# One decoder layer on one core: the scatters of GpSimd wait for transposed scores, and the stages stand in another order

## The chip, the cores and the metric

The kernel runs on one NeuronCore of a Trainium2 chip. The metric is the device time of one execution in microseconds. The kernel's instructions stand in one queue per engine: TensorE (PE), VectorE (DVE), ScalarE (ACT), GpSimd (POOL) and SyncE (SP, which issues most DMAs). Each queue is worked through in its written order, and the queues are tied together by semaphores alone.

## What is computed

Thirty-two sequences of 128 tokens and 128 channels go through causal self-attention with 16 heads of 8 channels, attention over a context of 128 tokens, and a mixture of eight experts (the best two per token) beside a shared expert, each behind a layer norm and added to its input:

```python
# x, ctx_1024: (32, 128, 128), fp32
q, k = q * f, k * f                                   # rotary factors
att = softmax(where(causal, q @ k.T / sqrt(8), min))  # 16 heads
x = x + (att @ v) @ W_proj.T + b_proj                 # of layernorm(x)
probs = softmax(qp @ kp.T / sqrt(128))                # one head, keys from ctx_1024
x = x + (probs @ vp) @ Wo.T + bo
rw, sel = top_k(softmax(h @ router_w.T), 2)           # h = layernorm(x)
x = x + sum over the two experts of rw * (silu(h @ w_gate) * (h @ w_up)) @ w_down
      + sigmoid(h @ gate_w.T) * shared expert of h
```

## The kernel before

Up to about 330 us the kernel works sequence by sequence (attention, cross-attention, norm, router). Then it runs the shared expert on the first three groups, 71 tiles of 128 token rows through their experts, and the shared expert on the other five groups. Only the first part is touched.

Its order is a table. `ORDER` holds a list of stages (name, ahead, part, which) for each engine. `timeline(engine)` counts a slot number s upward; in each slot it walks the engine's list from top to bottom and runs a stage for sequence b = s + ahead. So a larger ahead runs earlier, and a stage's place in the list sets its place within a slot. Four sequences form a group g; `norm_x`, `turn_x`, `project`, `route` and `ranks` run once for each. Between engines only differences count: adding one to every number of an engine moves nothing.

The stages of sequence b, in the order of its data:

- `project` (once per group, q and k in two 512-wide matmuls, L660; VectorE drains them, L1136).
- `scores` (L677 and masks L684) writes four PSUM banks, four heads in each. VectorE's `row_max` (L1157) takes the row maxima, parts 0 and 1 straight from PSUM, parts 2 and 3 from `s_copy`, into which ACT's `copy` (L945) has moved them.
- `turn_max` (L693) transposes the maxima, once all four parts are there; ACT copies them (L918), and an SP DMA places them as `max_row` (L473).
- `scores_t` computes the transposed scores in the same four banks: it starts from the maxima (four matmuls L702), adds q and k (L706) and masks (L711). ACT's four `exps` (L949) read it and free the banks for the next `scores`.
- `values` (L723), `tall_sums` (L731), `turn_y` (L737) and `attn_out` (L742, VectorE L1178 to L1183) finish self-attention. POOL's `attn_out` (L597) adds a bias into `x1b`.
- `norm_xattn` (L1188), `turn_x2` (L748, L749; ACT's copy `xcT`, L971), `xproject` (L755, L756), `xscores` (L762, VectorE L1201, ACT L984), `turn_xprobs` (L768) and `xout` (L773, VectorE L1211 to L1217, which reads `x1b`) are the cross-attention.
- `norm_ffn` (L1195) writes `xrow`; `turn_ffn` (L779) and `router` (L784, VectorE L1222 to L1225) follow. Per group VectorE's `route` (L1238 to L1263) and `ranks` (PE L790, VectorE L1270 to L1279) work out each token's place with its two experts.
- POOL's `scatter` (L591), two per sequence (k = 0 and 1), writes the 128 rows of `xrow` to these places in DRAM (`xs`). It waits for `routed`, which `ranks` sets. `norm_ffn` may overwrite a part of `xrow` only when the scatters of eight sequences earlier have landed.

The stages that aren't scores share four PSUM banks by the table `BANK`. A stage may fill its bank only when the stage before it in that bank has been drained.

Of the kernel before, what the change touches and what calls it, by code (L numbers as in the profile page):

```python
# [22 lines left out]
B = 32  # L23
# [7 lines left out]
NJ = NH // HJ  # L31
# [25 lines left out]

ORDER = {
    "SP": [
        ("turn_x2", 6, None, None),  # L60
        ("turn_max", 13, None, None),
        ("project", 16, 0, 0),
        ("project", 15, 1, 0),
    ],
    "POOL": [
        ("attn_out", 1, None, None),
        ("scatter", -5, 1, None),
        ("weights", -22, None, None),
        ("norm_x", 10, None, 0),
        ("scatter", -6, 0, None),  # L70
    ],
    "PE": [
        ("turn_x", 2, None, 0),
        ("ranks", -13, None, 0),
        ("xproject", -6, None, None),
        ("project", 1, 0, 0),
        ("project", 1, 1, 0),
        ("turn_max", -2, None, None),
        ("scores", -1, None, None),
        ("xout", -7, None, None),  # L80
        ("turn_x2", -5, None, None),
        ("turn_ffn", -8, None, None),
        ("xscores", -6, None, None),
        ("turn_y", -4, None, None),
        ("values", -3, None, None),
        ("scores_t", -2, None, None),
        ("project_v", 1, None, None),
        ("gate_up", -40, None, None),
        ("router", -8, None, None),
        ("attn_out", -4, None, None),  # L90
        ("tall_sums", -3, None, None),
        ("turn_xprobs", -6, None, None),
    ],
    "ACT": [
        ("turn_max", -3, None, None),
        ("xproject", -7, None, None),
        ("turn_x2", -6, None, None),
        ("copy", -2, 2, None),
        ("copy", -2, 3, None),
        ("turn_ffn", -9, None, None),  # L100
        ("values", -4, None, None),
        ("turn_y", -5, None, None),
        ("route", -13, None, 0),
        ("xscores", -7, None, None),
        ("rstd_ffn", -8, None, None),
        ("exps", -3, 0, None),
        ("project_v", 0, None, None),
        ("exps", -3, 1, None),
        ("exps", -3, 2, None),
        ("turn_xprobs", -7, None, None),  # L110
        ("exps", -3, 3, None),
        ("rstd_xattn", -5, None, None),
        ("split", -28, None, None),
        ("turn_x", 2, None, 0),
        ("weights", -37, None, None),
        ("rstd_x", 3, None, 0),
    ],
    "DVE": [
        ("row_max", 0, 2, None),
        ("xscores", -5, None, None),  # L120
        ("row_max", 0, 3, None),
        ("weights", -36, None, None),
        ("route", -11, None, 0),
        ("split", -33, None, None),
        ("router", -7, None, None),
        ("attn_out", -3, None, None),
        ("tall_sums", -2, None, None),
        ("turn_x", 1, None, 0),
        ("ranks", -11, None, 0),
        ("norm_x_stats", 8, None, 0),  # L130
        ("project", 3, 0, 0),
        ("norm_xattn", -3, None, None),
        ("project", 3, 1, 0),
        ("turn_xprobs", -5, None, None),
        ("norm_ffn", -6, None, None),
        ("row_max", 1, 0, None),
        ("xout", -5, None, None),
        ("row_max", 1, 1, None),
    ],
}  # L140
LATE = {"weights": NJ, "split": 2, "gate_up": 1}
# [19 lines left out]
FIRST_CONSTS = 4  # L161
STORES = 2
W_LOADS = 15
BANK = {"turn_xprobs": 2, "turn_x": 3, "turn_y": 2, "xproject": 0, "attn_out": 3, "values": 0, "xscores": 1, "turn_ffn": 3, "xout": 2, "turn_max": 2, "project_v": 2, "tall_sums": 1, "router": 0, "turn_x2": 0, "ranks": 3, "project": (3, 1)}


def bank_fills():

    count, fill = [0] * len(SLOT), {}
    for item in timeline("PE"):  # L170
        name = item[0]
        if name not in BANK:
            continue
        bank = BANK[name][item[2]] if name == "project" else BANK[name]
        fill[item] = (bank, count[bank])
# [20 lines left out]
def build(nc, x, ctx_in, W_attn, b_attn, W_proj, b_proj, Wk, Wv, bv, Wq, bq, Wo, bo, router_w,  # L196
          w_gate, w_up, w_down, sw_gate, sw_up, sw_down, gate_w, rope, lo_sign, out):
    ctx = ExitStack()
    with ctx:
# [314 lines left out]
        def _(pool):  # L514
            w = Waits(pool)
# [72 lines left out]
            def scatter(b, k):  # L588
                g, u = b // GB, b % GB
                w.ge(routed, g + 1)  # L590
                pool.indirect_dma_start(out=xs, out_offset=bass.IndirectOffsetOnAxis(ap=posu[:, g % 2, k, u:u + 1], axis=0),  # L591
                                        in_=xrow[:, g % 2, k, u, :], in_offset=None).then_inc(scattered[g % 2][u], 16)

# [5 lines left out]
            def weights(n):  # L599
                if n == 0:  # L600
# [3 lines left out]

            w.run("POOL", {"norm_x": norm_x, 
                   "attn_out": attn_out, "scatter": scatter, "weights": weights})

            for i in range(TILES):
# [819 lines left out]
```

## Time and profile before

| | before |
|---|---|
| runs | 505.64, 509.37, 1004.56 us; median 509.37 |
| profiled execution | 506.99 us, its span 505.0 us |
| TensorE, weight loads | busy 438.2 us (87%), 301.2 us (60%) |
| VectorE, ScalarE, GpSimd | 357.0 us (71%), 296.1 us (59%), 202.0 us (40%) |
| mean granted TensorE clock | 0.955 of full speed |
| DMA | mean 69 GB/s |

The span runs from the first to the last instruction, and the execution takes some 2 us more. Busy shares are means over the whole span. One of the three runs stands far above the other two.

### The profile page before, as it was taken

How to read it: one execution, taken by the hardware profiler on the slowest of the kernel's cores; microseconds unless marked ns; L12 is line 12 of the kernel's file. 1: busy time of each engine (PE TensorE's matmuls, PEld its weight loads, DVE VectorE, ACT ScalarE, POOL GpSimd, SP SyncE). 2: the span in 40 equal slices, each digit the busy share in tenths (PEclk: the TensorE clock that was granted, in tenths of full speed). 3: DMA queues.
4: the chain of work that ended last, by engine and by line, in shares of the span. 5: the costliest groups of instructions: out<-in, count | busy, mean ns of one | idle time of the engine just before them, and what ended most of it. 6: DMA issues, size and time to landing. Idle time of an engine off the chain costs nothing. (4 is left out here: it accounts for less than half of the span.)

```text
span 505.0 us, 13724 instructions
## 1 busy us (share of the span) xinstructions
PE 438.2 (87%) x4508; PEld 301.2 (60%) x4508; DVE 357.0 (71%) x1236; ACT 296.1 (59%) x951; POOL 202.0 (40%) x247
## 2 busy tenths in 40 slices
PE   4748899998998998989989977577999999989993
PEld 3313456664655555555555555356788778878873
DVE  5473576778778878776787676886576667756595
ACT  1125678877867778686787766642455545545520
POOL 7510200300803705507308025364366656555480
PEclk9967999999999999998999989669899999999998
DMA  7600001000111110110101014412232323223294
GB/s 196 170 23 23 24 7 45 15 28 30 45 39 45 36 55 24 47 44 29 56 30 50 17 33 124 130 54 76 55 94 78 87 81 90 79 74 86 91 315 125
DMA packets 41604, 34.69 MB, mean 69 GB/s; under 512 B 6464, under 2 KB 36432, under 8 KB 41536
## 3 DMA queue, kind: packets, MB, share of 16 engines
q1 hardware_dynamic: 36478, 24.51, 16.8%
q0 software_dynamic: 4320, 8.99, 5.3%
q8 instruction: 37, 0.61, 0.5%
q10 hardware_dynamic: 738, 0.33, 0.2%
q14 instruction: 31, 0.25, 0.2%
HBM read 17.26 MB, written 12.09 MB: 58 GB/s over the span
## 5 line engine op out<-in xcount | busy, mean ns | idle before, releaser
L591 POOL DMA_INDIRECT xs<-xrow,posu x64 | 65.0, 1015 | 147.3 <-DVE rsum L1279 133.7
L610 POOL DMA_INDIRECT ys<-ctx_t,xload x71 | 68.3, 962 | 57.8 <-ACT ctx_t L1044 55.3
L949 ACT ACTIVATE probs<-ps_scores 128x512 f32<-128x512 f32 x128 | 73.5, 613 | 8.7 <-PE ps_scores L711 7.5
L855 PE MATMUL ps_scores<-wide,xe 128*128 x213 | 68.6, 432 | 0.0
L1157 DVE TENSOR_REDUCE negmax<-ps_scores 128x4 f32<-128x512 f32 x64 | 42.8, 676 | 15.5 <-PE ps_scores L684 15.5
L1362 DVE COPY probs<-ps_shared 128x256 f32<-128x256 f32 x71 | 30.1, 425 | 24.0 <-PE ps_shared L863 23.6
L1034 ACT ACTIVATE xe<-ps_scores 128x128 fp32r<-128x128 f32 x71 | 19.7, 277 | 44.6 <-PE ps_scores L847 44.5
L872 PE MATMUL ps_shared<-wd,probs 128*128 x284 | 44.1, 278 | 0.1
L677 PE MATMUL ps_scores<-wide,qk 32*128 32x512 f32 x256 | 38.4, 671 | 5.8 <-ACT probs L949 4.4
L1157 DVE TENSOR_REDUCE negmax<-s_copy 128x4 f32<-128x512 f32 x64 | 42.8, 676 | 0.1
L1039 ACT ACTIVATE vst<-ps_scores 128x256 f32<-128x256 f32 x71 | 27.2, 383 | 20.4 <-PE ps_scores L855 20.4
L945 ACT ACTIVATE s_copy<-ps_scores 128x512 f32<-128x512 f32 x64 | 34.7, 598 | 7.5 <-PE ps_scores L684 7.5
L872 PEld LDWEIGHTS ps_shared<-wd,probs 128*128 128x128 f32 x284 | 37.2, 191 | 0.8 <-issue 0.5
L855 PEld LDWEIGHTS ps_scores<-wide,xe 128*128 128x128 f32 x213 | 35.9, 193 | 3.0 <-issue 0.2
L723 PE MATMUL ps_shared<-probs,vst 128*32 128x128 f32 x1024 | 35.4, 280 | 0.5 <-ACT xcT L971 0.4
L1356 DVE SCALAR_TENSOR_TENSOR vst<-vst,xload,ps_scores 128x256 f32<-128x256 f32 x71 | 33.5, 472 | 1.2 <-ACT vst L1039 1.2
L706 PE MATMUL ps_scores<-wide,qk 32*128 32x512 f32 x256 | 34.0, 604 | 0.0
L971 ACT ACTIVATE xcT<-ps_shared 128x256 f32<-128x256 f32 x32 | 12.3, 383 | 36.1 <-PE ps_shared L749 35.3
L1351 DVE TENSOR_TENSOR xe<-ps_scores,xe 128x128 fp32r<-128x128 f32 x71 | 20.7, 291 | 16.2 <-ACT xe L1034 12.9
L723 PEld LDWEIGHTS ps_shared<-probs,vst 128*32 128x32 f32 x1024 | 26.6, 112 | 5.0 <-ACT xcT L971 1.5
L847 PE MATMUL ps_scores<-ident,xload 128*128 128x128 f32 x71 | 20.7, 292 | 9.3 <-DMA xload<-xs 9.3
L863 PE MATMUL ps_shared<-ident,vst 128*128 128x128 f32 x142 | 27.3, 275 | 0.5 <-DVE vst L1356 0.5
(219 smaller groups left out, 1032.9 us busy)
## 6 DMA issues: line engine op xcount, KB each, us to landing
xload<-xs SPq DMA_DIRECT2D x71, 66.0 KB, 1.8
wide<-qk SPq DMA_DIRECT2D x64, 64.0 KB, 1.9
wide<-ys SPq DMA_DIRECT2D x8, 512.0 KB, 7.5
ctx_t<-in_ctx SPq DMA_DIRECT2D x32, 64.0 KB, 2.0
out_x<-res SPq DMA_DIRECT2D x8, 256.0 KB, 3.1
ys<-ctx_t,xload POOLq DMA_INDIRECT x71, 2.2
wd<-in_L_ffn_w_down SPq DMA_DIRECT2D x8, 128.0 KB, 3.5
xs<-xrow,posu POOLq DMA_INDIRECT x64, 2.6
```

The source lines that it names most:

```text
L591: pool.indirect_dma_start(out=xs, out_offset=bass.IndirectOffsetOnAxis(ap=posu[:, g % 2, k, u:u + 1], axis=0), in_=xrow[:, g % 2, k, u, :] ...
L610: pool.indirect_dma_start(out=ys, out_offset=bass.IndirectOffsetOnAxis(ap=xload_i[:, i % XL, C + 1:C + 2], axis=0), in_=ybuf[:, i % 4, :], ...
L677: pe.matmul(bank[j][:], qk[r, g % 2, 0, ts], k_heads[r, g % 2, :, ts], start=True, stop=True)
L706: pe.matmul(bank[j][:], qk[r, g % 2, 1, ts], q_heads[r, g % 2, :, ts], start=False, stop=True)
L723: mm = pe.matmul(bank[VW * i:VW * (i + 1), j * T:(j + 1) * T], vst[:, b % 4, h, :], probs[:, b % 2, h, :], start=True, stop=True, skip_gro ...
L855: mm = pe.matmul(PS[i % 2][:], a[:, i % 4, :], m[:, bass.ds(e, 1), :].rearrange("p a f -> p (a f)"), start=(r == 0), stop=(r == 2))
L872: mm = pe.matmul(PM[i % 2][:, 0:C], xhT[:, i % 3, f * 128:(f + 1) * 128], wd[:, bass.ds(e, 1), f, :].rearrange("p a c -> p (a c)"), start= ...
L945: act.activation(s_copy[:, j - 2, :], SC[score_bank(("scores", b), j)][:], ACT.Copy).then_inc(copied, 1)
L949: act.activation(probs[:, b % 2, j * HJ:(j + 1) * HJ, :].rearrange("p a t -> p (a t)"), SC[score_bank(("scores_t", b), j)][:], ACT.Exp)\
L1157: dve.reduce_max(negmax[:, b % 2, j * HJ:(j + 1) * HJ], part.rearrange("p (i t) -> p i t", i=HJ), axis=AX.X, negate=True).then_inc(maxed, 1)
L1356: dve.scalar_tensor_tensor(out=xh[:, i % 3, :], in0=xsilu[:, i % 3, :], scalar=xload[:, i % XL, C:C + 1], in1=PS[i % 2][:, FF:2 * FF], op0 ...
L1362: dve.tensor_copy(xhT[:, i % 3, :], PM[2 + i % 2][:, 0:FF]).then_inc(xe_hT, 1)
```

## The change

The diff has three parts. Only the first is a new instruction.

```diff
             def scatter(b, k):
                 g, u = b // GB, b % GB
                 w.ge(routed, g + 1)
+                w.ge(scored_t, NJ * min(B, b + 12 - k))
                 pool.indirect_dma_start(out=xs, ...
-BANK = {... "turn_x2": 0, ...}
+BANK = {... "turn_x2": 3, ...}
 ORDER = {
     "POOL": [
-        ("attn_out", 1, None, None),
-        ("scatter", -5, 1, None),
-        ("weights", -22, None, None),
-        ("norm_x", 10, None, 0),
-        ("scatter", -6, 0, None),
+        ("scatter", -16, 1, None),
+        ("norm_x", 4, None, 0),
+        ("scatter", -14, 0, None),
+        ("weights", -35, None, None),
+        ("attn_out", -5, None, None),
     ],
```

`scored_t` counts the transposed score banks, four per sequence. So scatter(b, 0) waits until `scores_t` of sequence b + 11 is through, scatter(b, 1) until that of b + 10. `turn_x2` moves from shared bank 0 to bank 3. The rest of the diff writes all five lists anew. Much of that only turns a list round, with each number one lower; what really changes place is shown here.

On VectorE, from the cross-attention maximum on, the order in a cycle without group stages was:

```order
L1201 TENSOR_REDUCE xneg<-ps_shared 128x1
L1157 TENSOR_REDUCE negmax<-s_copy 128x4
L1222 MAX mx<-ps_shared 128x8
L1223 COPY glog<-ps_shared 128x1
L1225 MAX_INDEX ix<-mx,ps_shared 128x8
L1178 TENSOR_TENSOR x<-ps_shared,res 128x128
L1180 BN_STATS st<-x 128x6
L1183 BN_AGGR mv<-st 128x2
L1163 RECIPROCAL ysum<-ps_shared 128x16
L1166 TENSOR_TENSOR yn<-ps_shared,ysum 128x128
L1188 TENSOR_SCALAR xn<-x,mv,rs 128x128
```

In the changed kernel, where every line number in this part is one higher, it is:

```order
L1202 TENSOR_REDUCE xneg<-ps_shared1 128x1
L1223 MAX mx8<-ps_shared0 128x8
L1224 COPY glog<-ps_shared0 128x1
L1226 MAX_INDEX ix8<-mx8,ps_shared0 128x8
L1179 TENSOR_TENSOR x1<-ps_shared3,res 128x128
L1181 BN_STATS st2<-x1 128x6
L1184 BN_AGGR mv2<-st2 128x2
L1196 TENSOR_SCALAR xrow<-res,mv3,rs3 128x128
L1158 TENSOR_REDUCE negmax<-s_copy 128x4 x2
L1164 RECIPROCAL ysum<-ps_shared1 128x16
L1167 TENSOR_TENSOR yn<-ps_shared1,ysum 128x128
L1189 TENSOR_SCALAR xn2<-x1,mv2,rs2 128x128
```

The two maxima from `s_copy` (`row_max`, parts 2 and 3) moved from in front of the router's MAX to behind `attn_out` and `norm_ffn` (the write of `xrow`). `norm_ffn` itself stood further down, after `xinv`, and moved ahead. The maxima of parts 0 and 1, which had `xout` between them, now stand together ahead of it.

On TensorE, between `scores` and `scores_t`, before:

```order
L773 MATMUL ps_shared2<-cm,xprobsT 128x128
L748 MATMUL ps_shared0<-ident,xn2 128x128
L749 MATMUL ps_shared0<-ident,ctx_t 128x128
L779 MATMUL ps_shared3<-ident,xrow 128x128
L762 MATMUL ps_shared1<-xcT,qa 128x128
L737 MATMUL ps_shared2<-ident,yn 128x128
L723 MATMUL ps_shared0<-probs,vst 32x128 x16
L702 MATMUL ps_scores0<-max_row,one_row4 128x512
```

and of the change, with what each waits for:

```order
L774 MATMUL ps_shared2<-cm,xprobsT 128x128 [waits bank_drained2]
L749 MATMUL ps_shared3<-ident,xn2 128x128 [waits ctx_loaded1,xn2_ready,bank_drained3]
L750 MATMUL ps_shared3<-ident,ctx_t 128x128
L763 MATMUL ps_shared1<-xcT,qa 128x128 [waits bank_drained0,bank_drained1]
L724 MATMUL ps_shared0<-probs,vst 32x128 x16
L780 MATMUL ps_shared3<-ident,xrow 128x128 [waits xn3_ready,bank_drained3]
L738 MATMUL ps_shared2<-ident,yn 128x128 [waits bank_drained2]
L703 MATMUL ps_scores0<-max_row,one_row4 128x512 [waits max_placed,maxed,copied]
```

`values` (L723, now L724) moved ahead of `turn_ffn` and `turn_y`. `turn_x2` now fills bank 3, which `turn_ffn` fills next. The order from `router` to `turn_max` stayed, but for `turn_x`, which moved from ahead of `xproject` to behind it, and for the second projection, which now stands behind `turn_max`. On ACT the two `copy` stages moved ahead of the copy to `xcT`.

On POOL, around the first scatters of a group, before:

```order
L597 TENSOR_TENSOR x1b<-x,bias 128x128 [waits bank_drained2,bank_drained3]
L591 DMA xs<-xrow,posu 34688x132 [waits routed]
L591 DMA xs<-xrow,posu 34688x132
L597 TENSOR_TENSOR x1b<-x,bias 128x128 [waits bank_drained2,bank_drained3]
L591 DMA xs<-xrow,posu 34688x132
L527 TENSOR_TENSOR xn<-res,mv 128x512 [waits x_rstd]
```

and of the change:

```order
L592 DMA xs<-xrow,posu 34688x132 [waits scored_t]
L598 TENSOR_TENSOR x1b<-x,bias 128x128 [waits bank_drained2,bank_drained3]
L592 DMA xs<-xrow,posu 34688x132
L592 DMA xs<-xrow,posu 34688x132 [waits scored_t,routed]
L598 TENSOR_TENSOR x1b<-x,bias 128x128 [waits bank_drained2,bank_drained3]
L592 DMA xs<-xrow,posu 34688x132
```

scatter(b, 1) stood behind `attn_out(b+6)` and scatter(b, 0) behind `attn_out(b+7)`. Now they stand behind `attn_out(b+10)` and ahead of `attn_out(b+9)`, so that one of each falls in every cycle.

## Rows read from the trace of the kernel before

**Rows 1.** The page, busy time, share of the span and instructions.

```profile
PE 438.2 (87%) x4508; PEld 301.2 (60%) x4508; DVE 357.0 (71%) x1236; ACT 296.1 (59%) x951; POOL 202.0 (40%) x247
```

**Rows 2.** Five stretches: bounds, length, busy us per engine, PEclk (granted clock), DMA.

```profile
162.11:170.70 8.59, 8.00 (x116) 5.06 (x113) 7.00 (x29) 6.84 (x22) 7.58 (x9) 1.00 0.13 42
214.96:222.94 7.98, 7.60 (x114) 4.71 (x110) 5.59 (x21) 6.36 (x21) 0.00 (x0) 1.00 0.13 44
222.94:233.57 10.63, 9.47 (x115) 5.30 (x112) 8.73 (x44) 7.11 (x24) 3.37 (x4) 0.84 0.12 35
241.55:250.69 9.14, 9.08 (x117) 5.32 (x114) 6.92 (x23) 6.47 (x21) 2.53 (x4) 1.00 0.14 47
258.67:267.99 9.32, 7.99 (x116) 4.74 (x113) 8.63 (x44) 7.15 (x23) 2.23 (x3) 1.00 0.12 39
```

**Rows 3.** Line L702: duration ns min/median/max, first and last start us.

```profile
L702 PE MATMUL ps_scores<-max_row,one_row x128: 464/498/792, 36.6 to 301.8; 1*128 1x512 f32 x128
```

**Rows 4.** Timeline of TensorE, 214.9 to 223: start, us, line, operation, [idle before].

```profile
214.96 0.50 PE L702 MATMUL ps_scores<-max_row,one_row 1*128 1x512 f32 x4
...
216.94 0.29 PE L784 MATMUL ps_shared<-wrT,x3T 128*128 128x9 f32 x2
...
218.65 0.28 PE L693 MATMUL ps_shared<-ident,negmax 128*16 128x128 f32 x1
...
219.14 1.14 PE L677 MATMUL ps_scores<-wide,qk 32*128 32x512 f32 x8 [0.21 <-ACT probs L949]
...
220.57 0.49 PE L773 MATMUL ps_shared<-cm,xprobsT 128*128 128x128 f32 x2
...
221.66 0.14 PEld L737 LDWEIGHTS ps_shared<-ident,yn 128*128 128x128 f32 x1 [0.25 <-DVE res L1211]
...
222.94 0.19 PEld L702 LDWEIGHTS ps_scores<-max_row,one_row 1*128 1x128 f32 x4 [0.20 <-ACT s_copy L945]
```

**Rows 5.** Timeline of VectorE, 214.9 to 227.

```profile
215.46 0.67 DVE L1157 TENSOR_REDUCE negmax<-s_copy 128x4 f32<-128x512 f32 x1
...
217.27 0.17 DVE L1222 MAX8 mx<-ps_shared 128x8 f32<-128x8 f32 x1 [1.13 <-PE ps_shared L784]
...
217.64 0.27 DVE L1178 TENSOR_TENSOR x<-ps_shared,res 128x128 f32<-128x128 f32 x1
...
218.37 0.23 DVE L1163 RECIPROCAL ysum<-ps_shared 128x16 f32<-128x16 f32 x1
...
222.07 0.66 DVE L1157 TENSOR_REDUCE negmax<-ps_scores 128x4 f32<-128x512 f32 x1
222.65 0.68 DVE L1157 TENSOR_REDUCE negmax<-s_copy 128x4 f32<-128x512 f32 x1
...
226.69 0.17 DVE L1222 MAX8 mx<-ps_shared 128x8 f32<-128x8 f32 x1
```

**Rows 6.** Timeline of ScalarE, 214.9 to 223.

```profile
218.44 0.65 ACT L949 ACTIVATE probs<-ps_scores 128x512 f32<-128x512 f32 x1
...
221.31 0.38 ACT L971 ACTIVATE xcT<-ps_shared 128x256 f32<-128x256 f32 x1 [1.26 <-PE ps_shared L749]
221.59 1.08 ACT L945 ACTIVATE s_copy<-ps_scores 128x512 f32<-128x512 f32 x2
```

**Rows 7.** Waits: who waited for whom, us in total, times, longest.

```profile
POOL xs L591 <- DVE rsum L1279: 133.7, 8, 20.4
...
PEld ps_shared L790 <- DVE x L1178: 7.8, 6, 1.8
...
PE ps_shared L790 <- DVE x L1178: 6.6, 6, 1.5
```

**Rows 8.** Line L1195 (`norm_ffn` on VectorE): duration ns min/median/max.

```profile
L1195 DVE TENSOR_SCALAR xrow<-res,mv,rs x32: 326/329/685, 82.1 to 328.6; 128x128 f32<-128x128 f32 x32
```

**Rows 9.** Timeline of SP's queue near 219.7: the placement of `max_row`.

```profile
219.67 0.59 SPq L473 DMA_DIRECT2D max_row<-max_rows  x1
```

More of the change, by code:

```diff
@@ L59 @@
     "SP": [
[L60 to L63, printed above, removed]
+        ("project", 24, 0, 0),
+        ("turn_max", 22, None, None),
+        ("project", 24, 1, 0),
+        ("turn_x2", 18, None, None),
     ],
     "POOL": [
-        ("attn_out", 1, None, None),
-        ("scatter", -5, 1, None),
-        ("weights", -22, None, None),
-        ("norm_x", 10, None, 0),
-        ("scatter", -6, 0, None),
+        ("scatter", -16, 1, None),
[3 more added lines that the diff above has]
+        ("attn_out", -5, None, None),
     ],
     "PE": [
-        ("turn_x", 2, None, 0),
+        ("scores_t", -3, None, None),
+        ("project_v", 0, None, None),
+        ("router", -9, None, None),
+        ("attn_out", -5, None, None),
+        ("tall_sums", -4, None, None),
+        ("turn_xprobs", -7, None, None),
         ("ranks", -13, None, 0),
@@ L76 @@
         ("project", 1, 0, 0),
+        ("turn_x", 2, None, 0),
+        ("turn_max", -2, None, None),
         ("project", 1, 1, 0),
-        ("turn_max", -2, None, None),
         ("scores", -1, None, None),
@@ L81 @@
         ("turn_x2", -5, None, None),
+        ("xscores", -6, None, None),
+        ("values", -3, None, None),
         ("turn_ffn", -8, None, None),
-        ("xscores", -6, None, None),
         ("turn_y", -4, None, None),
-        ("values", -3, None, None),
-        ("scores_t", -2, None, None),
-        ("project_v", 1, None, None),
         ("gate_up", -40, None, None),
[L89 to L92, printed above, removed]
@@ L93 @@
     ],
     "ACT": [
+        ("xscores", -8, None, None),
+        ("rstd_ffn", -9, None, None),
+        ("exps", -4, 0, None),
+        ("project_v", -1, None, None),
+        ("exps", -4, 1, None),
+        ("exps", -4, 2, None),
+        ("turn_xprobs", -8, None, None),
+        ("exps", -4, 3, None),
+        ("rstd_xattn", -6, None, None),
         ("turn_max", -3, None, None),
+        ("split", -30, None, None),
+        ("turn_x", 1, None, 0),
+        ("weights", -38, None, None),
+        ("rstd_x", 4, None, 0),
@@ L96 @@
         ("xproject", -7, None, None),
[L97 removed]
         ("copy", -2, 2, None),
         ("copy", -2, 3, None),
+        ("turn_x2", -6, None, None),
+        ("values", -4, None, None),
         ("turn_ffn", -9, None, None),
[L101 removed]
         ("turn_y", -5, None, None),
         ("route", -13, None, 0),
[L104 to L116, printed above, removed]
     ],
     "DVE": [
-        ("row_max", 0, 2, None),
+        ("norm_xattn", -4, None, None),
+        ("ranks", -12, None, 0),
+        ("turn_xprobs", -6, None, None),
+        ("project", 2, 1, 0),
@@ L120 @@
+        ("row_max", 0, 0, None),
+        ("row_max", 0, 1, None),
+        ("xout", -6, None, None),
         ("xscores", -5, None, None),
-        ("row_max", 0, 3, None),
+        ("norm_x_stats", 7, None, 0),
         ("weights", -36, None, None),
         ("route", -11, None, 0),
-        ("split", -33, None, None),
         ("router", -7, None, None),
+        ("turn_x", 1, None, 0),
         ("attn_out", -3, None, None),
+        ("norm_ffn", -6, None, None),
+        ("row_max", 0, 2, None),
@@ L127 @@
+        ("row_max", 0, 3, None),
+        ("split", -29, None, None),
         ("tall_sums", -2, None, None),
-        ("turn_x", 1, None, 0),
-        ("ranks", -11, None, 0),
-        ("norm_x_stats", 8, None, 0),
         ("project", 3, 0, 0),
[L132 to L138, printed above, removed]
@@ L163 @@
 W_LOADS = 15
-BANK = {"turn_xprobs": 2, "turn_x": 3, "turn_y": 2, "xproject": 0, "attn_out": 3, "values": 0, "xscores": 1, "turn_ffn": 3, "xout": 2, "turn_max": 2, "project_v": 2, "tall_sums": 1, "router": 0, "turn_x2": 0, "ranks": 3, "project": (3, 1)}
+BANK = {"turn_xprobs": 2, "turn_x": 3, "turn_y": 2, "xproject": 0, "attn_out": 3, "values": 0, "xscores": 1, "turn_ffn": 3, "xout": 2, "turn_max": 2, "project_v": 2, "tall_sums": 1, "router": 0, "turn_x2": 3, "ranks": 3, "project": (3, 1)}
 def bank_fills():
```

## The prediction

> **What bounds the kernel now.** The page's busy line comes first: TensorE is busy for 87% of the span, VectorE 71% [rows 1]. This is a mean over stages, so the next view is the table of stretches. The attention phase repeats one cycle per sequence. I cut it at the first of the four `max_row` matmuls (L702), which open `scores_t`. The first starts at 36.6 us, the last at 301.8 us [rows 3]: 31 cycles in 265.2 us, over half the span. A plain cycle takes 7.98 us, one with the two 512-wide projections 9.14, one with a group's routing 9.32 (10.63 once, at a granted clock of 0.84), one with a late `turn_x` 8.59 [rows 2]. TensorE is busy 7.60 of 7.98 us.
>
> The timeline of a plain cycle (from 214.96) shows what closes the loop. I write +t for us after 214.96. The first router matmul starts at +1.98, `turn_max` at +3.69, `scores` at +4.18, right after ACT's fourth exp (218.44 + 0.65 = +4.13), `xout` at +5.61 and the next `scores_t` at +7.98 [rows 4, 6]. So the first half ends with ACT's exps. `scores` to the next `scores_t` takes 3.80. In it TensorE waits 0.25 us for VectorE's `xout` and 0.20 for ACT's `s_copy` [rows 4].
>
> VectorE has slack there. Its fourth `row_max` of this sequence starts at +0.50 and takes 0.67, so it ends at +1.17, 2.5 us before `turn_max` needs it [rows 4, 5]. VectorE then waits 1.13 us for the router matmul [rows 5].
>
> POOL sits 133.7 us before its scatters, waiting for `ranks` [rows 7]. It looks large, but `x1b`, queued behind, is wanted by `xout` some two cycles later, and no wait of VectorE on `x1b` is among the longest. What it does delay is `norm_x` of groups 5 and 6, hence the 8.59 us cycles.
>
> **The scatter's wait.** Before, POOL issued eight scatters back to back after each `ranks`; now two per sequence. scatter(b, 0) waits for `scores_t` of b+11 and stands before POOL's `attn_out(b+9)`; on TensorE `scores_t(b+11)` stands before `attn_out(b+9)` in the same cycle, so POOL would have waited for the latter's result anyway. scatter(b, 1) waits for b+10, which is through when it is reached. Behind the waiting scatter stand `norm_x` and `x1b`: `x1b(b)` is wanted three cycles later, and `norm_x` now comes ahead of its `turn_x`. `norm_ffn(b)` needs scatter(b-8, 1) landed before it overwrites `xrow`. That is issued in the cycle before, at about +4.5, and has the rest of the cycle for a DMA. After the last `ranks` nine scatters stand in both orders. Cost 0, and the 0.5 to 0.6 us of a late `turn_x` in two cycles come back.
>
> **VectorE's order.** This is the term that counts. `row_max` of heads 8 to 15 (parts 2 and 3) stood before `router`; it now stands behind `router`, `attn_out` and `norm_ffn`. But TensorE's `turn_max` waits for all four parts, and TensorE issues that `router` matmul in the same cycle. So a chain closes: router matmul, VectorE, `turn_max`, `scores`. From rows of the plain cycle:
> - VectorE's router starts at 217.27, +2.31; `attn_out` starts 0.37 later and its three instructions last until 218.37, 0.73 [rows 5]: +3.41.
> - `norm_ffn`: 0.33 [rows 8]: +3.74.
> - first `row_max`: 0.58 from start to start (222.07 to 222.65), second 0.67 to its end [rows 5]: +4.99. I allow 0.05 for the semaphore (ACT's exp ended at 219.09, `scores` began at 219.14) [rows 4, 6].
> - `turn_max` then starts at +5.04 and takes 0.28 [rows 4]: `scores` at +5.32, against +4.18. Cost 1.14 per cycle.
>
> What comes back in the second half: `row_max` 0 and 1 are now adjacent, ACT does its two copies before `xcT` (it idled 1.26 us before it [rows 6]), and `values` no longer stands behind `turn_y`. The 0.25 and 0.20 us waits go, but `turn_ffn` now shares bank 3 with `turn_x2` and must wait until ACT has drained it after the copies. Bounds 0 and 0.45; I take 0.3. The two durations taken to their ends are upper values, so I round 1.14 - 0.3 to **+0.8 per cycle**.
>
> By kind of cycle, leaving out the first two, which have no `attn_out` yet:
> - 15 plain and 6 with projections: the first projection fills the new gap, but the second waits for `tall_sums`, behind the late `row_max`; again +0.8. 21 x 0.8 = 16.8.
> - 6 with routing: there VectorE reached `router` at 226.69, +3.75 [rows 5]. Without the two `row_max` ahead (2 x 0.58) that is +2.6; then 0.37 + 0.73 + 0.33 + 0.58 + 0.67 + 0.05 give `turn_max` at +5.3 and `scores` at +5.6, against 9.32 - 3.80 = +5.5 before. With the 0.3 given back, 0. TensorE already waits for VectorE here [rows 7].
> - 2 with a late `turn_x`: 7.98 + 0.8 - 8.59 = +0.2, 0.4 in all.
>
> `max_row`: issued 219.67, used 222.94, so it needs at most 3.3 us [rows 9, 4]. Afterwards it is issued near +5.9 and wanted near +8.8: close, but not shown to bind. The rest (SP's order, the splits two to four sequences earlier on VectorE, `weights`) lies in queues with slack, 0.
>
> **The clock.** TensorE will idle over 1 us per cycle before `turn_max`. Waits of this size stand before `ranks` now, six of them up to 1.8 us, and one was followed by the stretch at 0.84 [rows 7, 2], which cost 10.63 - 9.32 = 1.31 us. I add one more such stretch, 1.3.
>
> **Sum**: 16.8 + 0 + 0.4 + 1.3 = 18.5 us. The profiled execution took 506.99 us (span 505.0); the runs shown have a median of 509.37, of which one, 1004.56, is far out. 506.99 + 18.5 = **525.5 us**.
>
> **Rivals.**
> - *The clock falls often.* Most cycles gain an idle piece of a microsecond on TensorE, and a slow stretch lengthens the chain in turn. With a third of the 29 cycles hit, 10 x 1.31 = 13.1 instead of 1.3: 537.3. For it: the 0.84 stretch followed such a wait. Against it: five others were not followed by one [rows 7, 2]. The Trainium skill, "TensorE: Matmul & The Clock Gate", section on psum-queue depth-cycling, reports a kernel whose clock kept switching because TensorE idled briefly between groups of matmuls; by it this rival would be likelier than my count.
> - *POOL slows the chain.* A scatter is now issued in every cycle near VectorE's `norm_ffn`, which is on the chain. Its median is 329 ns, its longest 685 [rows 8]. With 0.36 us in each of 29 cycles: +10.4, 535.9. Against it: the median of 32 shows few were hit, with POOL busy beside many. The Trainium skill, "GPSIMD Engine Reference", section Specifications, says that POOL and VectorE share SBUF interfaces and collide when VectorE runs in a 2-port mode; the trace agrees at most in the longest value.
> - *The chain is hidden after all*, if the second `row_max` ends before +3.7, when TensorE reaches `turn_max`. Then only the 0.3 us per cycle counts: 21 x 0.3 = 6.3 and 1.2 from `turn_x`: 499.5, within 2%. It would need VectorE 1.3 us ahead of the rows above.
> - *Faster*: the chain is hidden and each cycle gives back all 0.45, 29 x 0.45 = 13.1 with 1.2: 492.7. It decides only if `turn_max` is not held by VectorE at all and the scores are held by nothing else; ACT's exps at +4.13 speak against it.
>
> **How the numbers follow.** My forecast 0.60, its own range 516 to 534 (21 cycles of 0.55, with the shorter reading of the two durations and all 0.45 given back, are 11.6 and give 518.6, less the same gain in the six routing cycles; 21 of 1.14, nothing given back, are 23.9 and with the rest give 532.6); the clock 0.17; POOL 0.07; hidden 0.12; faster 0.04. The range 511 to 539 holds the first three and a chain that is partly hidden; it leaves out the last two and the top of the clock's case, 2 in 10. By 2%, about what a measurement of this kernel can tell from no change: slower 0.80 (the first three but for the low edge of my own), within 0.16, faster 0.04.
>
> **What would show it.** In the profile of the changed kernel: TensorE's `turn_max` (L694) idle before it, released by VectorE's `negmax`, about 1.1 us in most cycles; the distance between first `max_row` matmuls near 8.8 us in plain cycles and 9.9 with projections, about unchanged with routing; VectorE's wait on the router gone or shorter, its two `s_copy` maxima after `xrow`; ACT's 1.26 us before `xcT` gone; POOL's long wait replaced by short ones. I am wrong if plain cycles stay at 8 us, or if the difference lies outside 53 to 302 us.

## The result, and the profile after

The changed kernel takes 529.18 us (median of 10 runs, 525.81 to 531.2), the kernel before, run beside it, 506.45 us (median of 10; one of them, 1004.56, is the same outlier as ahead of the prediction). The ratio is 1.043, with a 95% interval of 1.039 to 1.046: slower. The profiled execution of the changed kernel took 530.85 us with a span of 529.1, the profiled one of before 506.99 with 505.0. It is these two that are compared below: 23.9 us more.

The busy line of the page hardly moved against [rows 1]. The same work is done in a longer span:

```profile
PE 441.6 (83%) x4508; PEld 303.1 (57%) x4508; DVE 355.5 (67%) x1236; ACT 297.5 (56%) x951; POOL 201.4 (38%) x247
```

So the time is waiting, and the waits name it. These are the waits of the stretch 62 to 320 us, from one answer for each engine (who waited for whom: us in total, times, longest); where a line was met before, before's number is one lower:

```profile
PE ps_shared L694 <- DVE negmax L1158: 32.3, 28, 1.7
PE ps_shared L791 <- DVE x L1179: 1.4, 5, 0.5
...
DVE mx L1223 <- PE ps_shared L785: 37.2, 20, 2.2
...
ACT xcT L972 <- PE ps_shared L750: 1.3, 1, 1.3
...
POOL xs L592 <- PE ps_scores L712: 84.8, 15, 7.9
POOL x1b L598 <- DVE x L1179: 57.1, 12, 8.8
```

The first line is new: 28 times TensorE stands before `turn_max` until VectorE's row maxima are there, 32.3 us in all. In the chain that ended last VectorE's `negmax` (L1158) is now the largest item, 8% of the span. POOL's one long wait for `ranks` [rows 7] has become many of up to 8.8 us, of which more below. VectorE's wait for the router matmul has grown (1.13 us in [rows 5], now up to 2.2): with less to do before it, VectorE comes to it earlier.

This is the timeline of one cycle, cut from the first `max_row` matmul as before (start and duration in us, then line, operation, and in brackets the idle time before and what ended it). It is a plain one but for a `turn_x` on TensorE, which fills 0.4 us of the wait before `turn_max`: the wait is 1.05 us here and 1.5 in the cycles that have none. The length is the same.

```profile
171.39 0.51 PE L703 MATMUL ps_scores<-max_row,one_row 1*128 1x512 f32 x4
...
173.38 0.29 PE L785 MATMUL ps_shared<-wrT,x3T 128*128 128x9 f32 x2
173.70 0.17 DVE L1223 MAX8 mx<-ps_shared 128x8 f32<-128x8 f32 x1 [2.19 <-PE ps_shared L785]
...
174.07 0.27 DVE L1179 TENSOR_TENSOR x<-ps_shared,res 128x128 f32<-128x128 f32 x1
174.81 0.33 DVE L1196 TENSOR_SCALAR xrow<-res,mv,rs 128x128 f32<-128x128 f32 x1
...
175.06 1.27 DVE L1158 TENSOR_REDUCE negmax<-s_copy 128x4 f32<-128x512 f32 x2
176.47 0.27 PE L694 MATMUL ps_shared<-ident,negmax 128*16 128x128 f32 x1 [1.05 <-DVE negmax L1158]
176.67 1.14 PE L678 MATMUL ps_scores<-wide,qk 32*128 32x512 f32 x8
...
180.34 0.50 PE L703 MATMUL ps_scores<-max_row,one_row 1*128 1x512 f32 x4
```

Read it as one lap that crosses engines twice. The router matmul starts at +1.99 and VectorE's MAX at +2.31, as before [rows 4, 5]. Then VectorE does `attn_out`, `norm_ffn` (+3.42) and the two maxima (+3.67 to +4.94), and `turn_max` starts at +5.08, `scores` at +5.28 where it stood at +4.18. From `scores` to the next `scores_t` (the second half, below) it takes 3.67 us, before 3.80. The cycle is 8.95 us, before 7.98.

The stretch from the second `scores_t` to the last took 275.5 us (46.71 to 322.18), before 255.2: 20.3 of the 23.9 us. By kind of cycle, in us:

| cycles | before | after | together |
|---|---|---|---|
| 11 plain | 7.81 to 8.07 | 8.90 to 8.95 | +10.6 |
| 3 early plain ones | 7.37, 7.45, 7.97 | 7.82, 8.05, 8.69 | +1.8 |
| 5 with projections | 9.14 | 10.18 to 10.20 | +5.2 |
| an early one with projections | 8.92 | 9.56 | +0.6 |
| 3 with routing, at full clock | 9.32, 9.32, 9.42 | 9.30, 9.32, 9.32 | -0.1 |
| 2 with a late `turn_x` | 8.59, 8.58 | 8.95, 8.95 | +0.7 |
| 3 touched by a low clock in one of the two: routing, plain, routing | 10.63, 7.98, 9.32 | 9.33, 10.50, 8.95 | +0.9 |
| the last, with routing, clock low in both | 10.00 | 10.60 | +0.6 |

In each kernel the granted clock is low for a piece of two cycles here, one in the middle and the last. These are three stretches of the changed kernel around the first of its two, and its last cycle (bounds, length, busy us of PE, PEld, DVE, ACT, POOL, granted clock, DMA share, GB/s):

```profile
255.15:265.35 10.20, 9.44 (x113) 5.19 (x113) 6.94 (x23) 6.47 (x22) 2.42 (x3) 1.00 0.14 49
265.35:275.85 10.50, 9.01 (x109) 5.84 (x108) 6.91 (x31) 6.56 (x22) 2.42 (x3) 0.84 0.14 46
275.85:284.80 8.95, 7.66 (x113) 4.77 (x113) 7.48 (x34) 7.02 (x24) 2.42 (x3) 1.00 0.08 26
...
311.58:322.18 10.60, 8.40 (x86) 5.34 (x85) 7.73 (x42) 5.77 (x20) 2.41 (x3) 0.74 0.07 22
```

The second is a plain cycle that became 10.50; the third has routing and is short, as VectorE did part of `route` in the slow cycle. In before's last cycle the mean clock was 0.87, here 0.74. The mean granted clock of the whole run is 0.960, before 0.955.

### The profile page after: what moved, and what is told of

Its sections match the earlier page's. It is cut to its first block, busy times and chain, and to the rows that moved or that the text cites. A ratio compares the mean times of both kernels' runs of the same rounds, so it can differ in the third digit from the quotient of the medians.

```text
span 529.1 us, 13725 instructions
## 1 busy us (share of the span) xinstructions
PE 441.6 (83%) x4508; PEld 303.1 (57%) x4508; DVE 355.5 (67%) x1236; ACT 297.5 (56%) x951; POOL 201.4 (38%) x247
## 4 chain that ended last, share of the span: by engine, by line
PE 49%; DVE 20%; DMA 11%; issue 8%; ACT 7%; POOL 2%; SPq 2%; DVEq 0%; ACTq 0%; POOLq 0%
DVE negmax L1158 8%; PE ps_scores L678 6%; PE ps_shared L724 5%; DMA ys<-ctx_t,xload 5%; DMA xload<-xs 5%; PE ps_scores L707 5%; PE ps_scores L856 4%; ACT probs L950 4%; PE ps_shared L661 3%; PE ps_shared L873 2%; PE ps_scores L703 2%; PE ps_shared L774 2%; PE ps_scores L810 2%; PE ps_scores L712 2%; POOL xs L592 2%
## 5 line engine op out<-in xcount | busy, mean ns | idle before, releaser
L1158 DVE TENSOR_REDUCE negmax<-ps_scores 128x4 f32<-128x512 f32 x64 | 41.2, 686 | 26.8 <-PE ps_scores L685 26.8
L598 POOL TENSOR_TENSOR x1b<-x,bias 128x128 f32<-128x128 f32 x32 | 14.7, 460 | 68.9 <-DVE x L1179 68.4
L1158 DVE TENSOR_REDUCE negmax<-s_copy 128x4 f32<-128x512 f32 x64 | 40.6, 675 | 0.0
L694 PE MATMUL ps_shared<-ident,negmax 128*16 128x128 f32 x32 | 9.0, 281 | 37.8 <-DVE negmax L1158 37.8
L724 PE MATMUL ps_shared<-probs,vst 128*32 128x128 f32 x1024 | 36.3, 285 | 0.0
L1223 DVE MAX8 mx<-ps_shared 128x8 f32<-128x8 f32 x32 | 5.5, 173 | 45.2 <-PE ps_shared L785 45.2
```

What stands on the lines that cost most here:

```text
L724: mm = pe.matmul(bank[VW * i:VW * (i + 1), j * T:(j + 1) * T], vst[:, b % 4, h, :], probs[:, b % 2, h, :], start=True, stop=True, skip_gro ...
L1158: dve.reduce_max(negmax[:, b % 2, j * HJ:(j + 1) * HJ], part.rearrange("p (i t) -> p i t", i=HJ), axis=AX.X, negate=True).then_inc(maxed, 1)
```

## Experiments

Every time below is a median of its own runs, and every ratio is to the kernel before, run beside it. Cycle lengths are distances between first `max_row` matmuls, as above.

### Is it the place of the two maxima? (e1, e11)

The changed kernel, with only VectorE's two `row_max` moved back, to a place ahead of the router:

```diff
         ("xscores", -5, None, None),
+        ("row_max", 0, 2, None),
+        ("row_max", 0, 3, None),
         ("norm_x_stats", 7, None, 0),
 ...
         ("norm_ffn", -6, None, None),
-        ("row_max", 0, 2, None),
-        ("row_max", 0, 3, None),
         ("split", -29, None, None),
```

> The changed kernel, with the two maxima from s_copy put back ahead of VectorE's router (behind the cross-attention maximum); all else as changed. Theory (the chain router matmul, VectorE, turn_max sets the first half of a cycle): turn_max no longer waits, scores follow ACT's fourth exp at +4.2 us again, and with the second half of 3.67 us that the changed kernel shows a plain cycle takes about 7.85 us. 21 cycles of 8.94 - 7.85 give 23 us back: about 506 us. Rival (the scatter's wait, or the new orders on TensorE and ScalarE, cost the time): it stays within 3 us of the changed kernel, 526 to 532 us.

Measured: 507.19 us (10 runs), ratio 0.996 (0.992 to 1.000). Plain cycles take 7.85 us, those with projections 9.07. In the timeline of a plain cycle the two maxima now run while TensorE fills the scores, and nothing waits for them:

```profile
175.23 0.50 PE L703 MATMUL ps_scores<-max_row,one_row 1*128 1x512 f32 x4
175.26 1.27 DVE L1158 TENSOR_REDUCE negmax<-s_copy 128x4 f32<-128x512 f32 x2
...
177.54 0.17 DVE L1223 MAX8 mx<-ps_shared 128x8 f32<-128x8 f32 x1 [1.01 <-PE ps_shared L785]
...
178.92 0.28 PE L694 MATMUL ps_shared<-ident,negmax 128*16 128x128 f32 x1
179.41 1.14 PE L678 MATMUL ps_scores<-wide,qk 32*128 32x512 f32 x8 [0.21 <-ACT probs L950]
```

`turn_max` starts at +3.69 here, against +5.08, and `scores` at +4.18, as before the change. So one place in one list carries the whole loss, and everything else in the change (scatters, banks, TensorE's, ScalarE's and POOL's lists, the rest of VectorE's) is worth 0.13 us less per plain cycle. Whether this version beats the kernel before was left open by its interval, so it was run again:

> The kernel with the two maxima back ahead of VectorE's router once more, to place it against the kernel before. Its cycles from the third scores_t to the last add up to 243.9 us against 248.3, but its time after the last scores_t was longer in the one profile. If the cycles count in full, 502 to 504 us, 0.8% faster; if the stretch after them takes it back, within 0.4% of before.

Measured: 505.43 us (12 runs), ratio 0.993 (0.990 to 0.996). The gain is 0.7%, near the 0.8% expected if the cycles count in full. (In microseconds it is above the 502 to 504 expected, but the kernel before took 508.37 beside this run.) In the one profiled execution, 506.15 us, the stretch behind the last `scores_t` took 207.3 us, against 203.2 in the profile of before, which is nearly the 4.3 us that its cycles save; the twelve runs do not show that it always does.

### The same edit on the kernel before (e3)

```diff
     "DVE": [
-        ("row_max", 0, 2, None),
         ("xscores", -5, None, None),
-        ("row_max", 0, 3, None),
 ...
         ("attn_out", -3, None, None),
+        ("row_max", 0, 2, None),
+        ("row_max", 0, 3, None),
         ("tall_sums", -2, None, None),
```

> The kernel before, with one thing changed: the two maxima from s_copy moved from ahead of VectorE's router to behind its attn_out (norm_ffn stays where it was, further down). Theory: turn_max at +2.31 + 0.37 + 0.73 + 0.58 + 0.67 + 0.05 = +4.7, scores at +4.9 against +4.18, so 0.75 us in each of some 21 cycles: +16, about 522 us. Rival (the other parts of the change make the loss): within 2 us of before, 505 to 509 us.

Measured: 528.01 us (4 runs), 20.3 more than before, ratio 1.042 (1.037 to 1.047). The mechanism holds: this alone makes the kernel before as slow as the changed one. The size I expected, 16 us, was 4 us short. Plain cycles came out at 8.79 (+0.81), without `norm_ffn` in the chain, but those with projections at 10.17 (+1.03), and those with a `turn_x` at 9.07 to 9.14 where they took 7.98 to 8.59. So the total comes out like that of the changed kernel partly by chance. In one cycle with projections:

```profile
185.39 1.24 DVE L1157 TENSOR_REDUCE negmax<-s_copy 128x4 f32<-128x512 f32 x2
...
187.18 1.13 PE L660 MATMUL ps_shared<-xT,wqk 128*128 128x512 f32 x2 [0.76 <-DVE yn L1166]
...
188.14 0.27 PE L693 MATMUL ps_shared<-ident,negmax 128*16 128x128 f32 x1
```

The second projection waits until VectorE has drained `tall_sums` (`yn`, L1166), which stands behind the two maxima, and here `turn_max` stands behind that projection.

### How much of the chain is norm_ffn? (e2)

The changed kernel with the two maxima ahead of `norm_ffn`, behind `attn_out`:

```diff
         ("attn_out", -3, None, None),
-        ("norm_ffn", -6, None, None),
         ("row_max", 0, 2, None),
         ("row_max", 0, 3, None),
+        ("norm_ffn", -6, None, None),
```

> The changed kernel, with the two maxima moved one place up only, from behind norm_ffn to between attn_out and norm_ffn. Theory: the chain is shorter by norm_ffn alone, which starts 0.25 us before its successor (174.81 to 175.06) in the profile of the changed kernel; 21 to 27 cycles of 0.25 us give 5 to 7 us back, about 523 us, and turn_max comes 0.25 us earlier in each cycle. Rival (another wait ends just behind the chain, such as the placement of max_row): the time stays at 529 us, and a new wait stands before scores or scores_t.

Measured: 522.02 us (4 runs), ratio 1.029 (1.024 to 1.035); plain cycles 8.67 instead of 8.94, with `turn_max` still waiting for VectorE 28 times, 25.1 us in all. `norm_ffn`, 0.33 us long and 0.25 from its start to that of the maxima, is out of the chain, and that gave 0.27 us per plain cycle: there the chain is a sum in which each member counts. The cycles with projections stayed at 10.18, although `turn_max` comes at +4.81 in them instead of +5.07. What they wait for is the second projection, which stands behind `turn_max` and needs VectorE to have drained `tall_sums` (`yn`), and `yn` stands behind the maxima and `norm_ffn` in both orders.

A rival that this run can't tell is the placement of `max_row` by DMA, since it starts from `turn_max` and moves with it. The cycles with projections can: from `turn_max` to the next `scores_t` they take 5.1 us and plain ones 3.9, and the second half is 3.67 us in both. So `max_row` is not what it waits for.

### Does the second half give anything back? (e5)

The changed kernel with TensorE's `values` behind `turn_ffn` and `turn_y`, as before:

```diff
-        ("values", -3, None, None),
         ("turn_ffn", -8, None, None),
         ("turn_y", -4, None, None),
+        ("values", -3, None, None),
```

> The changed kernel, with TensorE's values put back behind turn_ffn and turn_y, as before; ScalarE's copies stay ahead of xcT and turn_x2 stays in bank 3. The second half (scores to scores_t) gave back 0.13 us, not 0.3: TensorE idles 0.20 us with no releaser ahead of turn_ffn, where it changes from 32-column to full-width matmuls. Theory A (that switch of shape is the loss): one switch fewer, 0.2 us less in each of 29 cycles, about 523 us. Theory B (turn_ffn must wait for ScalarE's xcT, which ends 3.0 us after scores began, and values then follows): values ends later than now by about 0.4 us, 29 cycles, about 540 us.

Measured: 544.36 us (2 runs), ratio 1.074 (1.066 to 1.083), plain cycles 9.70. In every cycle:

```profile
208.87 0.33 PE L780 MATMUL ps_shared<-ident,xrow 128*128 128x128 f32 x1 [0.70 <-ACT xcT L972]
```

`turn_ffn` fills the bank that `turn_x2` has filled, and ScalarE empties it only after its two copies. The 1.08 us of `values` hide this wait in the changed kernel. So `turn_x2`'s new bank and the new place of `values` belong together: the bank without the place costs 0.76 us per cycle.

### The scatter's wait (e7, e4, e8, e10)

First the changed kernel without the new instruction:

```diff
                 w.ge(routed, g + 1)
-                w.ge(scored_t, NJ * min(B, b + 12 - k))
```

> The changed kernel without the scatter's wait on transposed scores; its place in GpSimd's list stays. Theory (GpSimd's place in the list holds the scatter already, the wait adds nothing): 529 us within 2. Rival (scatters issued beside VectorE's chain slow it, or the wait holds x1b): 3 us or more to either side.

Measured: 528.9 us (4 runs), ratio 1.045 (1.039 to 1.051), plain cycles 8.94 as with the wait. The wait that gives the change its name costs nothing that I can see, and its 84.8 us on POOL are only the form that POOL's idle time takes.

Then the reverse: POOL's new list and the wait, on the kernel before.

```diff
     "POOL": [
-        ("attn_out", 1, None, None),
-        ("scatter", -5, 1, None),
-        ("weights", -22, None, None),
-        ("norm_x", 10, None, 0),
-        ("scatter", -6, 0, None),
+        ("scatter", -16, 1, None),
+        ("norm_x", 4, None, 0),
+        ("scatter", -14, 0, None),
+        ("weights", -35, None, None),
+        ("attn_out", -5, None, None),
     ],
 ...
+                w.ge(scored_t, NJ * min(B, b + 12 - k))
```

> The kernel before, with only GpSimd's list of the changed kernel and the scatter's wait on transposed scores. Theory: GpSimd's time is covered in both orders, and norm_x no longer comes late for two cycles: 505 to 507 us, at most 1 us faster than before. Rival (the wait holds back x1b or norm_ffn, or scatters in every cycle disturb other engines): 5 us or more slower, 512 us or above.

Measured: 536.92 us (4 runs), ratio 1.059 (1.050 to 1.067). This was a clear miss, and not by the wait. Four routing cycles took 12.76, 17.38, 17.34 and 17.35 us. Its waits, and the place where one of them ends:

```profile
POOL xn L527 <- ACT rs L927: 93.4, 5, 19.6
...
PE ps_shared L780 <- DVE xrow L1196: 17.7, 4, 5.6
```

```profile
163.55 0.20 ACT L927 ACTIVATE rs<-ln 128x4 f32<-128x4 f32 x1
163.84 1.03 POOL L527 TENSOR_TENSOR xn<-res,mv 128x512 f32<-128x512 f32 x1 [18.33 <-ACT rs L927]
...
171.56 0.45 DVE L1196 TENSOR_SCALAR xrow<-res,mv,rs 128x128 f32<-128x128 f32 x1 [5.41 <-DMA xs<-xrow,posu]
```

`norm_x` on POOL needs the group's `rstd_x` from ScalarE, which the list of before computes late. Earlier this did no harm, since no scatter that anyone needed stood behind `norm_x`. Now they do: the scatters go out only from 167.49 us on, and VectorE's `norm_ffn`, which may not overwrite `xrow` before they have landed, waits 5.41 us, and TensorE's `turn_ffn` for it. The cycle took 17.38 us instead of 9.32, so 5.6 us of wait are not all of it: the granted clock was 0.77 in it, and VectorE was busy for 11.28 us instead of 8.63. Its `posu` (L1278) took 0.90 us beside the first instruction of `norm_x`, 0.17 before. The changed kernel has `rstd_x` earlier in ScalarE's list: there POOL waits for it 9.2 us in all, five times.

I tried to take this away in two ways on e4, by moving the waiting stage back and by moving its producer ahead.

```diff
-        ("norm_x", 4, None, 0),
+        ("norm_x", 3, None, 0),
```

> The kernel before with GpSimd's list of the changed kernel and the wait, as in the run that came out 29 us slower, but norm_x one slot later, from 4 to 3. In that run GpSimd stood up to 19.6 us at norm_x, waiting for ScalarE's rstd_x, which in the order before comes later, and VectorE's norm_ffn waited for scatters queued behind it. Theory (it was norm_x, not the wait): cycles of 17.4 and 12.8 us go away, 506 to 509 us. Rival (the wait or the place of the scatters costs): still above 515 us.

Measured: 519.94 us (4 runs), ratio 1.027 (1.021 to 1.033). Another miss: POOL still waits for `rs` (48.0 us, up to 10.5), and routing cycles still take up to 12.76. A slot later is too little for a producer this late.

```diff
     "ACT": [
-        ("rstd_x", 3, None, 0),
+        ("rstd_x", 4, None, 0),
```

> The kernel before with GpSimd's list of the changed kernel and the wait (the run that was 29 us slower), and ScalarE's rstd_x one slot earlier, from 3 to 4, as the changed kernel has it; norm_x at 4. Theory (GpSimd stood at norm_x for rstd_x, with scatters behind it that norm_ffn needs): rstd_x comes a cycle, 8 to 9 us, earlier, the long waits of GpSimd before norm_x shrink from about 19 to about 9 us and are over before norm_ffn asks: no cycle above 9.4 us but for the clock, 505 to 509 us. Rival (the wait or the scatters' place costs by itself): cycles near 11 to 12 us stay, 515 us or more.

Measured: 513.4 us (5 runs), ratio 1.011 (1.007 to 1.014). Moving the producer by one slot takes most of e4's loss away, with the waits on `rs` at 49.6 us, none over 10.7. This is not yet the changed kernel's place, as the expectation says: its ScalarE list is turned, so that the same number 4 lies about one slot earlier still. Measured from `rs` to the `turn_x` of its group, it is 6.6 us in the kernel before (123.99 to 130.60), 15.6 in e10 (114.45 to 130.01) and 26.0 in the changed kernel (111.47 to 137.44). And e10 does not quite reach the kernel before:

```profile
117.68:127.00 9.32, 8.00 (x115) 4.75 (x112) 8.63 (x44) 6.63 (x22) 1.50 (x3) 1.00 0.10 32
152.10:163.42 11.32, 9.43 (x116) 5.39 (x112) 9.48 (x44) 6.74 (x22) 5.50 (x7) 0.85 0.16 50
188.52:199.74 11.22, 9.34 (x116) 5.31 (x112) 9.78 (x44) 6.54 (x22) 5.50 (x7) 0.85 0.17 50
224.84:234.92 10.08, 7.99 (x116) 4.75 (x112) 9.39 (x44) 6.63 (x22) 5.50 (x7) 1.00 0.18 56
```

These are its routing cycles, with the columns as above. The first has 3 instructions on POOL; in the others it has 7: the last of `norm_x`, which started late because it waited for `rs`, and the four scatters and two `x1b` queued behind it. VectorE is busy longer there for the same 44 instructions and the cycle takes 10.08 instead of 9.32; two of them have low clock as well. What grew is `route`, which POOL now works beside. These are rows of the last of the four, and then those of the first, where POOL stands still meanwhile:

```profile
225.62 1.01 POOL L592 DMA_INDIRECT xs<-xrow,posu  x1 [0.15 <-issue]
226.01 0.47 DVE L1240 TENSOR_TENSOR mx<-mx 128x32 f32<-128x32 f32 x1
226.66 0.47 POOL L598 TENSOR_TENSOR x1b<-x,bias 128x128 f32<-128x128 f32 x1
226.72 0.47 DVE L1246 TENSOR_TENSOR selb<-sel 128x32 bf16<-128x32 f32 x1
227.89 0.62 DVE L1256 COPY xrow<-xrow 128x512 f32<-128x512 f32 x1
```

```profile
118.84 0.19 DVE L1240 TENSOR_TENSOR mx<-mx 128x32 f32<-128x32 f32 x1
119.27 0.19 DVE L1246 TENSOR_TENSOR selb<-sel 128x32 bf16<-128x32 f32 x1
120.17 0.42 DVE L1256 COPY xrow<-xrow 128x512 f32<-128x512 f32 x1
```

By these three, 0.76 us, VectorE comes later to the router's MAX and so to `ranks`, and the cycle is longer by as much.

### The routing cycles (e9)

In e1 the four routing cycles of full clock still take 9.05 to 9.17: TensorE waits for VectorE before `ranks` six times, 6.9 us in all. I moved `ranks` of e1 later on both engines:

```diff
     "PE": [
         ("project_v", 0, None, None),
+        ("ranks", -14, None, 0),
 ...
-        ("ranks", -13, None, 0),
     "DVE": [
-        ("ranks", -12, None, 0),
 ...
         ("row_max", 0, 3, None),
+        ("ranks", -12, None, 0),
         ("norm_x_stats", 7, None, 0),
```

> The changed kernel with the two maxima back ahead of VectorE's router, and with ranks later: on TensorE behind project_v of the next cycle, on VectorE behind the two maxima of the next cycle. In the run with the maxima back a cycle with routing takes 9.1 us against 7.85, because TensorE waits ahead of ranks for VectorE, which is in route, and xproject and turn_max stand behind it. Theory: the routing cycle shrinks to about 8.4 us and the next one grows by at most 0.2, 6 cycles of 0.5 to 0.7 us, 3 to 4 us faster than that run, 502 to 504 us and ahead of the kernel before. Rival (the later ranks holds attn_out or the scatters): no gain, 506 us or more.

Measured: 505.5 us (12 runs), ratio 0.999 (0.996 to 1.003): no gain. Routing cycles fell from 9.17 to 8.83 (TensorE now waits for VectorE ahead of `xproject`, 7.3 us in seven times), and the cycle behind each rose from 7.85 to 8.97:

```profile
128.35 0.49 PE L743 MATMUL ps_shared<-wpT,ynT 128*128 128x128 f32 x2 [0.91 <-DVE posu L1278]
```

`attn_out` fills the bank that `ranks` now holds, and waits for VectorE to empty it (`posu`, L1278). The wait was moved, not removed: the rival of the expectation.

## Why the prediction was right

It said 525.5 us, 511 to 539, slower at 0.80, by VectorE's two maxima closing a chain through TensorE. The time is 529.18 and the mechanism is shown from both sides: taking only those two stages back removes all of the loss (e1, e11), and putting only them there makes 20.3 us of loss (e3). The number is good for a lesser reason than the mechanism: of 18.5 us forecast and 24.0 found, the cycles are 2.4 us over their term, the late `turn_x` 0.3, and 3.7 lie where nothing was forecast, while the clock took 0.8 less in the cycles than its term. Point by point:

- **The chain, +1.14 us.** Predicted `turn_max` at +5.04 and `scores` at +5.32, measured +5.08 and +5.28: +1.10. Summing starts from rows of before on a path that did not exist yet was good to 0.04 us.
- **Given back in the second half, 0.3 of 0 to 0.45.** Measured 0.13 (3.80 to 3.67), a term that was mis-sized. ScalarE's idle 1.26 us before `xcT` [rows 6] is gone as forecast, and so is TensorE's wait for `xout`. But the weight loads ahead of the `max_row` matmuls still stand idle for 0.17 us, and those ahead of `turn_ffn` for 0.20, with no releaser in the profile:

```profile
179.97 0.14 PEld L780 LDWEIGHTS ps_shared<-ident,xrow 128*128 128x128 f32 x1 [0.20 <-issue]
...
180.33 0.19 PEld L703 LDWEIGHTS ps_scores<-max_row,one_row 1*128 1x128 f32 x4 [0.17 <-issue]
```

- Such gaps stand in every cycle where TensorE goes over from 128x32 tiles to 128x128, then to 1x128; not at every change of shape, as none stands between `turn_max` and `scores` (128x16 to 32x128). The 0.20 us that [rows 4] puts down to `s_copy` was probably one of them: ScalarE's copies had ended at 222.67 [rows 6], 0.27 us before the load at 222.94. One more of them now stands behind `values`. This is read from the traces and was not isolated, so why less came back than forecast stays open.
- **21 cycles at +0.8.** Eleven plain cycles cost 10.6, three early ones 1.8, the one in the low clock counts as another 0.96, six with projections 5.9: 19.2 us instead of 16.8. A plain cycle costs 1.10 less 0.13, some 0.96. One with projections costs 0.1 us more. The first projection fills part of the gap before `turn_max`, and the second waits for `tall_sums` behind the late maxima, both as forecast, but the price of that second wait was taken to be the same 0.8. It is this wait that sets these cycles, and not `turn_max` (e2): `yn` ends at +5.42, the second projection starts at +5.47, and `scores` at +6.53, against +5.35 before.

```profile
185.41 0.27 PE L694 MATMUL ps_shared<-ident,negmax 128*16 128x128 f32 x1 [0.63 <-DVE negmax L1158]
185.47 0.29 DVE L1167 TENSOR_TENSOR yn<-ps_shared,ysum 128x128 f32<-128x128 f32 x1
185.81 0.30 PEld L661 LDWEIGHTS ps_shared<-xT,wqk 128*128 128x128 f32 x2 [0.34 <-DVE yn L1167]
```

- **Routing cycles, 0.** Measured -0.1 for three of them. There the maxima only changed places with the router in a cycle in which TensorE waited for VectorE already [rows 7]. That it came out so even is in part luck. The forecast put `scores` at +5.5 before, by taking 3.80 for the second half; in the trace it stood at +5.26 and the second half took 4.06. Afterwards it is +5.65 and 3.67: the first half lost 0.39 us where 0.1 was forecast and the second gave back 0.39 where 0.3 was.
- **The late `turn_x`, +0.4.** Measured +0.7, since the plain cycle they now equal is 8.95 and not 8.8.
- **The clock, +1.3.** There was no further low stretch: two in this phase before and two after. The cycles they touch add -0.1 (the three of the table's row, less the 0.96 counted above) and, the last one, +0.6. TensorE idled 0.3 to 1.7 us before `turn_max` in 28 cycles, and the clock fell in two of them, so the rival at 0.17, that it would fall in a third of them, is refuted. (The forecast counted one of six waits before `ranks` as followed by a low clock; it was two, the second in the last cycle, granted clock 0.87.) The Trainium skill, "TensorE: Matmul & The Clock Gate", section on psum-queue depth-cycling, reports another kernel whose clock kept switching with such idling; this kernel's trace does not show it. A small part may be there all the same: the mean granted clock of all 12 executions of the changed kernel is 0.948 and that of e1, whose `turn_max` does not wait, is 0.948 too, against 0.958 for the 48 of the kernel before that ran beside the experiments. So if it is real, it goes with the new lists and not with the maxima.
- **POOL on the chain**, the rival at 0.07, did not come in this kernel: with a scatter in every cycle `norm_ffn` takes what it took in [rows 8]. In e4, e8 and e10 POOL does slow VectorE.

```profile
L1196 DVE TENSOR_SCALAR xrow<-res,mv,rs x32: 315/330/559, 82.2 to 349.7; 128x128 f32<-128x128 f32 x32
```

- **The scatter's wait, 0.** Right for this change (e7). The reason was incomplete. I named who stands behind the waiting scatter, but not what `norm_x`, which the list moved ahead of scatters, waits for itself. Its cover is ScalarE's earlier `rstd_x`, and e4 shows the price without it: 29 us, more than the whole change.
- **Outside the cycles, 0.** Here lies the largest part of the miss: 3.7 us in the profiled executions (203.2 to 206.9 behind the last `scores_t`). 1.0 us of it is the clock. Ahead of the last `ranks` stand twelve shared-expert matmuls, of which six ran at the lower level before, and all twelve after (0.43 us from start to start; the last five before followed one another by 0.23 to 0.24). The first fence is of before, the second of after:

```profile
333.69 0.40 PE L809 MATMUL ps_scores<-xT_hi,wgs_lo 128*128 128x512 f32 x1
333.92 0.39 PE L809 MATMUL ps_scores<-xT_hi,wgs_hi 128*128 128x512 f32 x1
```

```profile
352.46 0.63 PE L810 MATMUL ps_scores<-xT_hi,wgs_lo 128*128 128x512 f32 x1
352.88 0.63 PE L810 MATMUL ps_scores<-xT_hi,wgs_hi 128*128 128x512 f32 x1
```

- From the last `scores_t` to the last group's `routed` it takes 36.1 us after, 34.4 before, and 35.9 to 38.0 in e1, e2, e5, e7, e9 and e11, which share the new lists, against 33.9 to 35.1 in e3, e4, e8 and e10, which keep the old ones (but for POOL's in the last three). So some 2 us there go with the lists and not with the maxima. But the granted clock of this stretch goes with them as well: 0.66 to 0.71 with the new lists, 0.71 to 0.79 with the old. How much of the 2 us is the clock, and which stage lowers it, stays open. The rest, from there to the end of the span, took 170.8 us after and 168.9 before, and differs from profile to profile by more than that (164.8 to 172.0).

With these, 506.99 + 20.3 + 3.7 = 530.99, the 530.85 of the profile within 0.2.

## What to carry to other kernels

In a kernel with hand-written orders, follow one lap of the loop across the engines, and ask of each stage that is moved what it is queued behind now and whether the other engine needs it in the same lap; 1 us in a lap of 8 costs 4% even where the engine that is late is busy for only 67% of the span. Here two maxima that TensorE needs stood behind an instruction that waits for TensorE: the producer should go ahead of it. Before a stage is moved past others on a queue, look up its own wait too and where that is released: the waiting stage carries everything behind it, and its producer has to move with it. A wait that shows 80 us in a profile can be worth nothing, and one of 1.0 to 1.5 us in most laps be the whole loss. A lap also has variants, here the cycles with projections: what sets the plain one need not set the others.

## What the runs showed of the hardware

`norm_ffn` on VectorE, 128x128 fp32 within SBUF, takes 0.33 us in nearly all of its executions. In e8, which lets it run beside POOL's 128x512 addition over the same length of time, it took four times as long:

```profile
166.54 1.35 DVE L1196 TENSOR_SCALAR xrow<-res,mv,rs 128x128 f32<-128x128 f32 x1
166.54 1.27 POOL L585 TENSOR_TENSOR res<-res,bias 128x512 f32<-128x512 f32 x1
```

The Trainium skill, "GPSIMD Engine Reference", section Specifications, says that the two engines share SBUF interfaces and that there is contention when VectorE runs in a 2-port mode or has two SBUF inputs. This row agrees with it, as far as it goes: it does not show in which mode VectorE ran.

It is not `norm_ffn` alone. `posu` (L1278) took 0.80 to 0.90 us instead of 0.17 each of the 8 times that it ran beside POOL's first instruction of `norm_x` (e4, e8), and in e10 L1240, 128x32 with two inputs, took 0.47 to 0.48 us instead of 0.19 beside a scatter (three times). Up to the last `scores_t` of all twelve kernels, no execution of `norm_ffn`, `posu`, L1240, L1246 or L1256 was noticeably slow while POOL was idle. Not everything beside POOL is slow: in the changed kernel, with a scatter on POOL in every cycle, `norm_ffn` takes 0.33 us in most cycles and 0.56 at the longest.
